# Pairwise sums of softmax exponents on VectorE, and the quantization's exact remainders split between ScalarE and GpSimd, in an attention and int4-linear layer

## The diff under test

The sums' matmuls are taken out of `values` into `totals`. For the first seven of the eight groups, VectorE adds the exponents of key tile 2m + 1 to those of tile 2m in place (`add_pair`), after the matmul against v has read tile 2m, and one matmul against ones then serves both tiles; the last group keeps a matmul for each tile. In the quantization the first two of VectorE's three steps are taken apart: ScalarE forms the products near * minus_hi and near * minus_lo (`high_product`, `low_product`), and GpSimd adds each to what is left of w (`left_step`), in halves of 512 columns; VectorE keeps the third step (`quotient_step`). The reload of a weight tile now waits for the second remainder, since the low product is written over the tile. All values of `TIMES`, and with them the order of work on each engine, are replaced by others (only the entries of new and removed functions are shown).

```diff
@@ -180,218 +180,237 @@
...
+        "totals": {
+            0: (48.501476, 0.073759), 1: (84.05353, 0.325366), 2: (95.6745, 0.59974), 3: (102.296399, 1.264707),
+            4: (120.638816, 1.74477), 5: (132.875591, 4.183362), 6: (151.366085, 0.25147), 7: (158.128538, 1.204233),
+        },
...
-        "exact_step": {
-            0: (65.013513, 0.051347), 1: (68.673415, 0.04431), 2: (73.390145, 3.519777), 3: (83.99948, 1.657886),
-            4: (92.517563, 1.929788), 5: (101.724415, 0.998068), 6: (108.221142, 0.293619), 7: (111.032574, 0.046381),
+            0: (50.353444, 0.632735), 1: (50.442043, 0.244651), 2: (50.459716, 0.549761), 3: (59.379664, 0.370414),
...
+        "quotient_step": {
+            0: (110.141997, 0.02), 1: (123.24657, 0.067435), 2: (138.191362, 4.497308), 3: (148.593687, 5.073147),
+            4: (162.379638, 0.02096), 5: (202.672986, 0.089982), 6: (221.30522, 0.088215), 7: (221.508941, 0.539902),
         },
...
+        "add_pair": {
+            0: (109.978287, 0.076557), 1: (121.904002, 8), 2: (137.716282, 8), 3: (152.687712, 0.202089), 4: (190.906761, 0.135565),
+            5: (206.898296, 0.525989), 6: (213.145698, 0.020317),
+        },
...
+        "left_step": {
+            0: (27.91908, 0.677576), 1: (29.655729, 1.88697), 2: (32.325784, 2.186196), 3: (42.950594, 1.18783),
+            4: (68.758874, 0.166161), 5: (81.847169, 0.075003), 6: (102.946823, 8), 7: (116.741653, 0.157727),
+        },
...
@@ -499,11 +518,12 @@
         q_done, q_hi, q_lo, q_in = sem("q_done"), sem("q_hi"), sem("q_lo"), [sem(f"q_in{n}") for n in range(2)]
         mx_done, mx_taken, mx_joined, mx_turned, mxt_done, mxt_steps = (sem(n) for n in ("mx_done", "mx_taken", "mx_joined", "mx_turned", "mxt_done", "mxt_steps"))
         neg_in = [sem(f"neg_in{n}") for n in range(2)]
-        sc_done, exp_done, cut_done, v_done, o_sums_done = (sem(n) for n in ("sc_done", "exp_done", "cut_done", "v_done", "o_sums_done"))
+        sc_done, exp_done, cut_done, v_done, pairs_added, o_sums_done = (sem(n) for n in ("sc_done", "exp_done", "cut_done", "v_done", "pairs_added", "o_sums_done"))
         at_out, sums_out, compact_in, recip_done, recip_out, rec_in, at_normed = (sem(n) for n in (
             "at_out", "sums_out", "compact_in", "recip_done", "recip_out", "rec_in", "at_normed"))
         w_in, quant_steps = [sem(f"w_in{n}") for n in range(WB)], sem("quant_steps")
-        absmax_done, left_done, quotient_done, clipped = (sem(n) for n in ("absmax_done", "left_done", "quotient_done", "clipped"))
+        absmax_done, high_done, low_done, left_done, quotient_done, clipped = (sem(n) for n in (
+            "absmax_done", "high_done", "low_done", "left_done", "quotient_done", "clipped"))
         near_done, back_done = sem("near_done"), sem("back_done")
         wf_out = [sem(f"wf_out{n}") for n in range(2)]
         wo_in, wo_hi_done, wo_lo_done = [sem(f"wo_in{n}") for n in range(2)], sem("wo_hi_done"), sem("wo_lo_done")
@@ -535,10 +555,14 @@
 
             return max((n for n in range(g) if (n in EARLY) == (g in EARLY)), default=None)
 
+        def totals_after(units):
+
+            return -(-units // 2) if units <= LAST * KB else LAST * KB // 2 + units - LAST * KB
+
         def units_read(eng, units):
 
             eng.wait_ge(v_done, units)
-            eng.wait_ge(o_sums_done, units)
+            eng.wait_ge(o_sums_done, totals_after(units))
 
 
         @block.sync
@@ -591,7 +615,7 @@
                 if WB <= n < KT:
                     sp.wait_ge(absmax_done, n - WB + 1)
                 elif n >= KT:
-                    sp.wait_ge(left_done, 2 * HV * (n - KT) + HV)
+                    sp.wait_ge(left_done, 2 * HV * (n - KT + 1))
                 u = (n + WB) % KT
                 sp.dma_start(w_tile[n % WB], wf[u * P:(u + 1) * P, :]).then_inc(w_in[n % WB], 16)
 
@@ -725,6 +749,8 @@
                                  start=True, stop=True).then_inc(mx_done, 1)
 
             def turn_maxima(g):
+                if g == 0:
+                    pe.wait_ge(ident_in, 16)
                 pe.wait_ge(mx_joined, g + 1)
                 pe.wait_ge(mx_taken, (g + 1) * MX)
                 bank_free(g, MX)
@@ -753,16 +779,27 @@
                 pe.wait_ge(cut_done, t * KB + n + 1)
                 if n == 0 and t:
                     pe.wait_ge(at_out, t)
-                    pe.wait_ge(sums_out, t)
                 if n == 0 and t == 0:
                     pe.wait_ge(v_set, 1)
-                    pe.wait_ge(ones_set, 1)
                     pe.wait_ge(q_lo, EARLY[-1] + 1)
                 for h in range(HPG):
                     last = nc.tensor.matmul(out_ps[h * D:(h + 1) * D, STEP * n:TQ], v[:, n, :], prob(n)[:, h, :], start=(n == 0), stop=(n == KB - 1))
                 last.then_inc(v_done, 1)
+
+            def totals(t, m):
+
+                step = 2 if t < LAST else 1
+                n = step * m
+                if t < LAST:
+                    pe.wait_ge(pairs_added, t * KB // 2 + m + 1)
+                else:
+                    pe.wait_ge(cut_done, t * KB + n + 1)
+                if m == 0 and t:
+                    pe.wait_ge(sums_out, t)
+                if m == 0 and t == 0:
+                    pe.wait_ge(ones_set, 1)
                 for h in range(HPG):
-                    last = nc.tensor.matmul(sum_ps[h * D:(h + 1) * D, STEP * n:TQ], ones[:, :], prob(n)[:, h, :], start=(n == 0), stop=(n == KB - 1))
+                    last = nc.tensor.matmul(sum_ps[h * D:(h + 1) * D, STEP * n:TQ], ones[:, :], prob(n)[:, h, :], start=(n == 0), stop=(n == KB - step))
                 last.then_inc(o_sums_done, 1)
 
             items = [(-3.0 + 0.9 * half + 0.02 * k, project_kv, half, k) for half in range(HV) for k in range(KT)]
@@ -772,6 +809,8 @@
             items += [(t_turn(g), turn_maxima, g) for g in range(NG)]
             items += [(t_score(t, i), score, t, i) for t in range(NG) for i in range(SC)]
             items += [(t_values(t, n), values, t, n) for t in range(NG) for n in range(KB)]
+            items += [(t_values(t, 2 * m + 1) + 0.2, totals, t, m) for t in range(LAST) for m in range(KB // 2)]
+            items += [(t_values(LAST, n) + 0.01, totals, LAST, n) for n in range(KB)]
             items += [(-0.3, turn_values)]
             def attend(s, k0, k1):
                 half, t = A_ORDER[s]
@@ -880,7 +919,7 @@
                 nc.scalar.copy(at[:, t, :], out_ps[:, :]).then_inc(at_out, 1)
 
             def take_sums(t):
-                act.wait_ge(o_sums_done, (t + 1) * KB)
+                act.wait_ge(o_sums_done, totals_after((t + 1) * KB))
                 if t:
                     act.wait_ge(compact_in, 16 * t)
                 nc.scalar.copy(sums[:, :], sum_ps[:, :]).then_inc(sums_out, 1)
@@ -918,6 +957,22 @@
             def wkv_high():
                 act.wait_ge(wkv_in, 16)
                 nc.scalar.copy(wkvs[:, :, 0:2 * D], stage_wkv).then_inc(wkv_hi, 1)
+
+            def high_product(u, j):
+
+                if j == 0 and u >= 2:
+                    act.wait_ge(wf_out[u % 2], 16 * (u // 2))
+                act.wait_ge(near_done, KT * u + j + 1)
+                cols = slice(j * P, (j + 1) * P)
+                nc.scalar.activation(res[u % 2][:, cols], near[u % 2][:, cols], ACT.Copy, scale=minus_hi[:, u * KT + j:u * KT + j + 1]).then_inc(high_done, 1)
+
+            def low_product(u, j):
+
+                if j % GH == 0:
+                    act.wait_ge(left_done, u * 2 * HV + j // GH + 1)
+                cols = slice(j * P, (j + 1) * P)
+                nc.scalar.activation(w_tile[(u + FIRST) % WB][:, cols], near[u % 2][:, cols], ACT.Copy,
+                                     scale=minus_lo[:, u * KT + j:u * KT + j + 1]).then_inc(low_done, 1)
 
             def quantized_back(u, j):
 
@@ -978,6 +1033,8 @@
             items += [(t_wo(k), wo_high, k) for k in range(KT)]
             for u in range(KT):
                 items += [(t_quant(u, 0.50 + 0.30 * j / KT), near_integers, u, j) for j in range(KT)]
+                items += [(t_quant(u, 0.82 + 0.20 * j / KT), high_product, u, j) for j in range(KT)]
+                items += [(t_quant(u, 1.15 + 0.20 * j / KT), low_product, u, j) for j in range(KT)]
                 items += [(t_quant(u, 1.95 + 0.25 * j / KT), quantized_back, u, j) for j in range(KT)]
             items += [(t_ats(t), ats_high_first, t) for t in range(2)] + [(t_ats(t) + 0.2, ats_high, t) for t in range(QB)]
             items += [(t_weight(u) + 0.01, wt_high, u) for u in range(KT)]
@@ -1087,23 +1144,16 @@
                     ins = nc.vector.tensor_scalar(minus_lo[:, :], half_lo[:, :], -1.0, None, ALU.mult)
                 ins.then_inc(quant_steps, 1)
 
-            def exact_step(u, i, j):
-
-                w, n, r = grouped(w_tile[(u + FIRST) % WB]), grouped(near[u % 2][:, :]), grouped(res[u % 2])
+            def quotient_step(u, j):
+
+                n, r = grouped(near[u % 2][:, :]), grouped(res[u % 2])
                 half = j // GH
```

(61 more changed lines are left out.)

201 lines of the change are left out of this document (98 added, 103 removed), and 14 rows, old and new, of the table TIMES.

## The program it belongs to

```python
qkv = x @ Wqkv                                  # q: 32 heads of 32; k, v: 32 wide
scores = einsum("bqhd,bkd->bhqk", q, k) * 32 ** -0.5 + slopes[h] * (pos_k - pos_q)
probs = softmax(where(pos_k <= pos_q, scores, -1e30))
attn = einsum("bhqk,bkd->bqhd", probs, v).reshape(B, S, H) @ Wo
x = layernorm(x + attn)
wg = weight.reshape(out, 8, 128)                # groups of 128 along the input
scale = max(abs(wg), -1) / 7
wq = clip(round(wg / scale), -8, 7) * scale
x = layernorm(x + x @ wq.T + bias)
```

## Baseline

| | |
|---|---|
| time, median of 3 | 354.26 us (353.23 to 355.7) |
| the profiled execution | 354.4 us, span 352.7 us on its slowest core |
| spans of the eight cores | 349.3 to 352.7 us |
| PE busy | 326.5 us (93%) |
| PE weight loads busy | 221.2 us (63%) |
| DVE (VectorE) busy | 265.4 us (75%) |
| ACT (ScalarE) busy | 188.2 us (53%) |
| POOL (GpSimd) busy | 79.4 us (23%) |

### Its profile

The page is one execution under the profiler, slowest core; times in us unless marked ns, Lnnn a source line. Parts: engine busy times, 40 slices in busy tenths (PEclk is TensorE's granted clock), DMA queues, the critical chain, the costliest instruction groups (busy, mean ns, idle before and its releaser), DMA issues.

```text
span 352.7 us, 6236 instructions; the slowest of 8 cores (349.3 to 352.7 us)
## 1 busy us (share of the span) xinstructions
PE 326.5 (93%) x2128; PEld 221.2 (63%) x2128; DVE 265.4 (75%) x789; ACT 188.2 (53%) x475; POOL 79.4 (23%) x114
## 2 busy tenths in 40 slices
PE   0599998999999999999999999999999999999992
PEld 0467756645635765765855445477378888888881
DVE  2429799998999898889999949398148957754184
ACT  3426300497894777786787979853553532221000
POOL 0000050030150120930372608730120013220000
PEclk9999999999899699999999999999999999999998
DMA  6999791506165544286482482514041463200022
GB/s 144 310 335 256 220 171 20 180 2 93 60 90 137 166 72 112 72 168 187 92 129 90 137 142 59 155 54 137 15 180 59 167 193 115 63 3 0 0 121 119
DMA packets 16696, 42.55 MB, mean 121 GB/s; under 512 B 3940, under 2 KB 4324, under 8 KB 16664
## 3 DMA queue, kind: packets, MB, share of 16 engines
q1 hardware_dynamic: 16328, 41.74, 44.9%
q0 software_dynamic: 336, 0.41, 1.0%
HBM read 29.32 MB, written 6.35 MB: 101 GB/s over the span
## 4 chain that ended last, share of the span: by engine, by line
PE 72%; issue 10%; DVE 6%; DMA 6%; ACT 4%; SPq 1%; DVEq 0%
PE ps L836 13%; PE ps L780 12%; PE ps L692 10%; PE ps L749 9%; PE ps L762 8%; PE ps L765 8%; PE ps L724 5%; PE ps L678 3%; DMA probs<-x_own 2%; DVE unused L1028 2%; ACT probs L875 2%; DMA qs<-xo 2%; PE ps L813 2%; DMA w_raw<-wq 2%; DVE mx L1028 1%
## 5 line engine op out<-in xcount | busy, mean ns | idle before, releaser
L1028 DVE CUSTOM_DVE_ANT_0 unused<-ps,distance 128x256 bf16<-128x256 f32 (+2 forms) x192 | 104.1, 597 | 11.1 <-PE ps L724 10.4
L875 ACT ACTIVATE probs<-ps 128x512 f32<-128x512 f32 (+7 forms) x256 | 91.0, 419 | 28.6 <-PE ps L749 24.9
L749 PE MATMUL ps<-qs,ks 116*128 116x512 f32 (+4 forms) x176 | 73.5, 429 | 3.4 <-ACT probs L875 2.3
L724 PE MATMUL ps<-ks,qs 96*128 96x256 f32 (+2 forms) x192 | 71.4, 394 | 2.2 <-DVE mxf L1028 0.8
L692 PE MATMUL ps<-xw,wqs 128*128 128x512 f32 x192 | 52.5, 409 | 12.8 <-DVE xw L1003 12.8
L749 PEld LDWEIGHTS ps<-qs,ks 116*128 116x128 f32 x176 | 34.0, 196 | 33.9 <-ACT probs L875 28.8
L692 PEld LDWEIGHTS ps<-xw,wqs 128*128 128x128 f32 x192 | 37.4, 199 | 19.7 <-DVE xw L1003 12.8
L724 PEld LDWEIGHTS ps<-ks,qs 96*128 96x128 f32 x192 | 37.8, 200 | 15.3 <-DVE mx L1028 6.0
L1251 POOL TENSOR_SCALAR_AFFINE_SELECT probs<-probs 128x256 f32<-128x256 f32 x64 | 26.8, 429 | 90.4 <-ACT probs L875 89.9
L762 PE MATMUL ps<-probs,v 128*32 128x64 f32 (+7 forms) x512 | 43.3, 409 | 0.1
L765 PE MATMUL ps<-probs,ones 128*32 128x64 f32 (+7 forms) x512 | 42.4, 406 | 0.0
(11 more groups left out here) (122 smaller groups left out, 405.1 us busy)
## 6 DMA issues: line engine op xcount, KB each, us to landing
wst<-wf SPq DMA_DIRECT2D x13, 512.0 KB, 6.4
qs<-xo SPq DMA_DIRECT2D x18, 256.0 KB, 5.6
w_raw<-wq SPq DMA_DIRECT2D x8, 512.0 KB, 5.9
wf_d<-wst SPq DMA_DIRECT2D x8, 512.0 KB, 5.4
w_raw<-wo SPq DMA_DIRECT2D x8, 512.0 KB, 4.2
w_raw<-wf_d SPq DMA_DIRECT2D x8, 512.0 KB, 3.9
probs<-x_own SPq DMA_DIRECT2D x4, 512.0 KB, 10.2
probs<-x_other SPq DMA_DIRECT2D x4, 512.0 KB, 14.5
```

The lines of the kernel that those rows point to most:

```text
L724: nc.tensor.matmul(mx_ps[use_of(g, m) % MXB][:, 0:keys], qs[0:3 * D, g % 2, h, q * P:(q + 1) * P], ks[0:3 * D, k0:k0 + keys], start=True, ...
L749: nc.tensor.matmul(o, ks[0:KR, n * P:(n + 1) * P], qs[0:KR, t % 2, h:h + heads, STEP * n:TQ], start=True, stop=True).then_inc(sc_done, 1)
L875: nc.scalar.activation(prob(n)[:, h, :], sc_ps[(t * SC + i) % SCB][:, at_col:at_col + N], ACT.Exp, scale=SLOPE[t * HPG + h]).then_inc(exp_ ...
L1028: nc.vector.tensor_tensor_reduce(out=unused[:, m % 2, 0:keys], in0=mx_ps[use % MXB][:, 0:keys], in1=distance[:, d0:d0 + keys], scale=1.0, ...
```

## Forecast, written ahead of the run

From 50 to 250 us, TensorE (178 us), VectorE (173) and ScalarE (181) would be level, allowing 188 us, 12 gained at best. Half given back leaves about 6 us off 354.26: 348 us predicted, 80% between 338 and 360.

## Measured

The kernel now needs 7.5% more time.

The changed kernel takes 381.08 us, the median of three runs (380.28 to 381.5), against 354.26 us: a ratio of 1.0745 with a 95% interval of 1.0701 to 1.0789, so 26.8 us more. The prediction was 348 us, between 338 and 360.

What follows compares the result with a forecast made beforehand.

Steps and rivals of the forecast that it cites:

- TensorE is the longest, and what leaves it shortens the stretch: From 50 to 250 us, TensorE is busy 194 of 200 us; about 16.5 us of sums' matmuls leave it.
- Half of the gain for the new dependences: Attention stretch, 50 to 250 us: of a gain of 12 us at best, half is given back for new waits, leaving about 6.
- the denominators' wait for VectorE: Attention stretch: softmax denominators now wait for VectorE; one of several new waits sharing the half given back, without its own size.
- VectorE gains 5 us net: Attention stretch: VectorE loses 39 us of exact quantization steps and gains 28 pair additions of about 34 us, so 5 net relief.
- ScalarE takes on 40 us, GpSimd 43: Attention stretch: ScalarE gets 128 products, 40 us; GpSimd gets 32 remainder additions of 1,347 ns, 43 us.
- The way to the other side: Eight attention groups: late exponents and cuts cost TensorE 1.5 us each beyond the gain, 366 us; slower by over 1%: 0.25.

## Afterwards

### Why the prediction was wrong

**The main cause.** After the change TensorE stands idle where it hardly did before. VectorE takes the row maxima of eight groups; in the seven joints between one group's maxima and the next, TensorE multiplies the exponents with v and ones while VectorE quantizes and, after the change, adds the pairs. Behind the last maximum nothing changed, 130.0 and 129.8 us. The joints took 64.3 us before and 86.7 after, 22.4 of the 25.8 us by which the span grew. TensorE was busy in them for 62.6 and 64.3 us, and idle for 1.7 and 22.4. With the pair additions taken out it idled 4.3 us there, the joints took 76.6 us and the kernel 368.9: so most of the idle time is the sums' new dependence on VectorE. With GpSimd's remainder additions cut to 8 of 512 columns it idled 10.6 us, and the kernel took 364.4: much of the dependence's price is that VectorE is slowed beside GpSimd. The 16.3 us that this kernel gains on the change are a bound for it, since the cut also shortens the way from ScalarE to VectorE. The other half of the joints' growth, 11.7 us, is there without either: with the operations of the kernel before put into the changed order of work the joints took 76.0 us, with 69.8 us of work on TensorE and 6.2 idle, and the kernel 374.0 us. The parts don't add up. In the changed order the quantization's split alone gained 5 us on these 374.0, the additions alone lost 25 or more, both lost 7.

**TensorE is the longest, and what leaves it shortens the stretch.** This step failed, in its size and in its reasoning. The forecast took 16.5 us off the sums' row of 42.4 us. That row lies over the row against v, since the two sets alternated; in the changed order, where they stand apart, the same 512 sums' matmuls took 34.4 us and the changed kernel's 288 took 27.7, so 6.7 us went. And a sum over 200 us can't show where an engine waits. In the sixth joint the matmuls against v and ones took 8.0 us before and 9.4 us after, though half of the sums' had gone, since these waited for additions on VectorE. Where an engine with 97% is paced by a neighbour with 89% at the place of the change, the place decides.

**Half of the gain for the new dependences.** The forecast named the denominators' wait for VectorE, but gave all new waits together 6 us, with no row for it. TensorE waited 16.1 us for pair sums, 3.9 and 3.3 of them in two joints where VectorE's list has eight third quantization steps between the first addition and the next. No run moved these.

**VectorE gains 5 us net.** This term was mis-sized: VectorE's busy time rose by 20.9 us. The additions took 45.2 us and not 34, and the third quantization step, whose instruction isn't changed, 29.6 us and not the 20.0 of before. The forecast priced the additions from, and left the third step as in, a kernel in which GpSimd was busy 23% of the span and not 36%. Here are two sets of eight third steps of the changed kernel, one with a remainder of GpSimd under way and one without (VectorE's timeline, then GpSimd's):

```profile
146.33 3.19 DVE L1154 SCALAR_TENSOR_TENSOR near<-wst,inv,near 128x128 int16<-128x128 f32 x8 [1.56 <-POOL wst L1309]
...
183.44 2.17 DVE L1154 SCALAR_TENSOR_TENSOR near<-wst,inv,near 128x128 int16<-128x128 f32 x8
```

```profile
145.02 2.52 POOL L1309 TENSOR_TENSOR wst<-wst 128x512 f32<-128x512 f32 x2
```

GpSimd's additions end at 147.54, 1.21 us after VectorE's first step began; the eight steps take 1.02 us longer. In this place VectorE loses nearly the time that GpSimd works beside it. The Trainium skill says of this, on the page "SBUF — State Buffer", in the section "Who interferes with whom", that a VectorE instruction with two SBUF inputs contends with a GpSimd instruction that reads SBUF, and that one with at most one SBUF input, outside its two-port modes, doesn't. The trace agrees on both, since the maxima, which read PSUM and one SBUF tile, kept 597 and 598 ns in the mean, and one of 512 columns beside a remainder took 0.69 us, as others did. With the remainders cut to 8 columns VectorE was busy 268.9 us, 17 less than with them.

**ScalarE takes on 40 us, GpSimd 43.** ScalarE's was near (its busy time rose by 34.5 us), GpSimd's low: 57.8 us more. Its side of the collisions made a remainder 1,552 ns and not 1,347, so 49.3 us of remainders; the rest of the rise is in its other instructions, such as the cuts, 477 ns and not 429.

**The way to the other side.** The forecast named late exponents behind products and late cuts behind remainders, with 366 us. In the changed kernel neither shows: TensorE waited 0.7 us for exponents and 2.2 us for cuts. The late exponents came only when the products were set between them by hand in an order near the old one: 33.0 us of waiting, and 420.7 us for the kernel.

**The order of work.** The forecast gave the new order no price of its own; that it gave back half of the gain was for the new dependences alone. With the old operations in the new order the kernel lost 19.7 us. This is not the order's price to the microsecond, since there the first two quantization steps had to stand in a place that the change doesn't have, and a stretch of maxima with such a block in it took 23.1 us, against 18.7 in the changed kernel. The old order isn't the remedy either, as the 420.7 us show, measured with one placing by hand. Which items of the new order cost was not found. Moving two query projections out of the joints made the kernel slower, 394.4 us against 380.7. With the old operations the same move made the stretches of maxima longer and held GpSimd's cuts behind an item that waits for the last projection.

### What to carry to other kernels

Read what a change is worth at the place where it acts, from the timeline of the engines side by side, and not from busy sums over the whole stage: work taken from the fullest engine is free only if it doesn't come back as a dependence on its neighbour. Work moved to GpSimd isn't off VectorE's hands while VectorE has instructions with two SBUF inputs; price both as if one after the other, as a bound. And in a kernel of fixed in-order lists measure a new order with the old operations first: here that run alone lost 19.7 us, though not all of it need be the order's.

### What was not expected of the hardware

Beside GpSimd, VectorE's instructions with two SBUF inputs lost much of the time shared: the eight third steps lost 1.02 us in 1.21 us of overlap, while GpSimd's two remainders there took 2.52 us, where one that began at 141.25, with little of VectorE beside it, took 1.29. Beside pair additions both sides were stretched: four additions took 7.73 us beside GpSimd's remainders and 4.71 us with the remainders cut, and two of the remainders beside them took 4.31 us.

TensorE's granted clock was 0.83 and 0.87 from 90 to 130 and from 130 to 170 us, a mix of its levels of 2.4 and 1.2 GHz; before, one of these stretches showed 0.87. It was 0.50 from 99.5 to 106.1 us, from 123.4 to 130.0 and from 150.7 to 160.7. Just ahead of these TensorE had been idle for 3.0, 2.9 and 2.3 us or more, waiting for a maximum in the first case and for pair sums in the others. What that cost by itself was not measured. In the joints the clock was below 1.00 in two of seven, 0.85 over 14.1 us and 0.88 over 12.6, and in none before; that is some 7 us at 1.2 GHz, and as an estimate from these rows at most half of it, 3.6 us of the joints' 22.4, is the clock's.
